# Logits from raw x with centred class weights, and a reordered front of the expert stages

## What was changed

The logits are computed from x itself with class weights from which their mean over the 256 values is subtracted; the division by the deviation and the shift by the maximum go into the exponential, one tile at a time, with the sum of the exponentials taken along. The scores stay undivided. Of the constants only four are made ahead of the first stage; the others follow in it. Class weights and bias are loaded once. The zeros go first in the queue, the second fetch last. Rows 0 to 7 are normalised on GpSimd, 8 to 15 on ScalarE. Choice and ranks go by quarters of 4 tiles, and the marks of the first experts by halves.

```diff
             for q in range(4):
                 ts = slice(q * NT // 4, (q + 1) * NT // 4)
                 sp.dma_start(x[:, ts, :], x_in.rearrange("(t p) m -> p t m", p=P)[:, ts, :]).then_inc(x_loaded[q], 16)
+                if q == 0:
+                    sp.dma_start(c["wcls_raw"][:, :], w_cls).then_inc(w_loaded, 16)
+            sp.dma_start(c["bias"][:, :], bias.rearrange("(a n) -> a n", a=1).to_broadcast([P, EZ])).then_inc(c["bias_loaded"], 16)
...
             step = Steps(pool, made)
             step(pool.memset(ident[:, :], 0.0))
             step(pool.memset(ident16[:, :], 0.0))
-            step(pool.memset(away16[:, :], 0.0))
...
+            step(pool.memset(zeros[:, :], 0.0))
             step.done()
...
+def late_constants(pool, c):
+    before, away16, future, own, own16, same_hi = (c[k] for k in ("before", "away16", "future", "own", "own16", "same_hi"))
+    step = Steps(pool, c["late_made"])
+    step(pool.memset(away16[:, :], 0.0))
...
+    assert step.n == LATE_STEPS
...
+            def zero(a):
                 sp.dma_start(acc_dram[a].rearrange("(p t) m -> p t m", p=P),
                              c["zeros"][:, 0:M].unsqueeze(1).to_broadcast([P, ROWS_DRAM // P, M])).then_inc(acc_zeroed, 16)
+
+            for a in range(SUMS):
+                zero(a)
+            fetch(0)
             for q in range(4):
                 ts = slice(q * NT // 4, (q + 1) * NT // 4)
-                wait_xn(sp, (q + 1) * NT // 4)
+                if (q + 1) * NT // 4 <= ON_POOL:
+                    sp.wait_ge(xn_pool, (q + 1) * NT // 4)
+                else:
+                    sp.wait_ge(xn_act, (q + 1) * NT // 4 - ON_POOL)
                 sp.dma_start(token_rows[:, ts, 0:M], xn[:, ts, :]).then_inc(xn_stored, 16)
-            fetch(1)
             for h in range(2):
                 hs = slice(h * HALF, (h + 1) * HALF)
-                sp.wait_ge(score_ready, h + 1)
+                sp.wait_ge(exp_done, (h + 1) * HALF)
                 sp.dma_start(token_rows[:, hs, M:ROW], score[:, hs, 0:E]).then_inc(score_stored, 16)
+            fetch(1)
...
+            if first:
+                late_constants(pool, c)
             pool.iota(iota_t[:, :], [[1, T]], base=0, channel_multiplier=0,
                       allow_small_or_imprecise_dtypes=True).then_inc(iota_made, 1)
+            pool.wait_ge(scale_ready, 1)
+            for t in range(ON_POOL):
+                pool.tensor_scalar(xn[:, t, :], x[:, t, :], mv[:, t, 0:1], small[:, 2, t:t + 1],
+                                   ALU.subtract, ALU.mult).then_inc(xn_pool, 1)
...
+            def exponent(q):
+                act.wait_ge(max_ready, q + 1)
+                for i in range(QUARTER):
+                    t = q * QUARTER + i
+                    nc.scalar.activation(score[:, t, :], logit_bank[q][:, i, :], ACT.Exp, bias=small[:, 9, t:t + 1],
+                                         scale=small[:, 2, t:t + 1], accum_out=small[:, 5, t:t + 1]).then_inc(exp_done, 1)
+
+            nc.scalar.activation(primed[:, :], c["spare"][:, :], ACT.Sqrt).then_inc(table_primed, 1)
+            evict(0)
+            if first:
+                act.wait_ge(cls_banked, 1)
+                nc.scalar.activation(wcls_t[:, :, :], lg[:, 0:MC, :], ACT.Copy).then_inc(cls_copied, 1)
+            for q in range(1, 5):
+                evict(q)
             act.wait_ge(var_ready, 1)
             nc.scalar.activation(small[:, 1, :], small[:, 0, :], ACT.Sqrt).then_inc(root_done, 1)
-            nc.scalar.activation(primed[:, :], c["spare"][:, :], ACT.Exp, scale=0.0).then_inc(exp_primed, 1)
-            act.wait_ge(cls_banked, 1)
-            nc.scalar.activation(wcls_t[:, :, :], lg[:, 0:MC, :], ACT.Copy).then_inc(cls_copied, 1)
-            act.wait_ge(scale_ready, 1)
-            normalize(ON_ACT[0])
-            normalize(ON_ACT[1])
-            for q in range(NT // 2):
-                evict(q)
-                if q < 2:
-                    normalize(ON_ACT[q + 2])
-                if q == 5:
-                    exponent(0)
+            act.wait_ge(table_primed, 1)
+            nc.scalar.activation(primed[:, :], c["spare"][:, :], ACT.Exp, scale=0.0).then_inc(table_primed, 1)
+            exponent(0)
+            evict(5)
             exponent(1)
+            evict(6)
+            evict(7)
+            for q in range(2, 4):
+                for t in range(ON_POOL + (q - 2) * QUARTER, ON_POOL + (q - 1) * QUARTER):
+                    normalize(t)
+                exponent(q)
...
+                if first:
+                    pe.wait_ge(x_loaded[q // 2], 16)
                 if q >= 2:
                     pe.wait_ge(xt_copied, q - 1)
                 for t in range(2):
                     for ch in range(MC):
                         ins = pe.transpose(xt_bank[q % 2][:, (t * MC + ch) * P:(t * MC + ch + 1) * P],
-                                           xn[:, 2 * q + t, ch * P:(ch + 1) * P], c["ident"][:, :])
+                                           x[:, 2 * q + t, ch * P:(ch + 1) * P], c["ident"][:, :])
                 ins.then_inc(xt_banked, 1)
-                if q == 1:
+                if first and q == 0:
+                    pe.wait_ge(cls_centred, 1)
+                    for ch in range(MC):
+                        ins = pe.transpose(lg[:, ch, :], wcls[:, ch * P:(ch + 1) * P], c["ident"][0:EZ, 0:EZ])
+                    ins.then_inc(cls_banked, 1)
...
-            for h in range(2):
-                ts = slice(h * HALF, (h + 1) * HALF)
-                keep_warm((12, 26)[h])
-                pe.wait_ge(mask_ready, h + 1)
-                pe.matmul(rank[:, ts, :], c["before"][:, :], mask16[:, ts, 0:E], start=h == 0, stop=False,
+            if first:
+                pe.wait_ge(c["late_made"], LATE_STEPS)
+            for q in range(4):
+                ts = slice(q * QUARTER, (q + 1) * QUARTER)
+                keep_warm(8)
+                pe.wait_ge(mask_ready, q + 1)
+                pe.matmul(rank[:, ts, :], c["before"][:, :], mask16[:, ts, 0:E], start=q == 0, stop=False,
...
+            def find_max(q):
+                dve.wait_ge(logits_ready, q + 1)
+                v(dve.tensor_reduce(big[:, q * QUARTER:(q + 1) * QUARTER], logit_bank[q], AX, ALU.max))
+
+            def scale_max(q):
+                qs = slice(q * QUARTER, (q + 1) * QUARTER)
+                v.done()
+                dve.scalar_tensor_tensor(shift[:, qs], big[:, qs], -1.0, inv[:, qs], ALU.mult, ALU.mult).then_inc(max_ready, 1)
+
+            if first:
+                dve.wait_ge(c["w_loaded"], 16)
+                v(dve.tensor_reduce(wcls_sum[:, 0:1], wcls_raw[:, :], AX, ALU.add))
+                v.done()
+                v(dve.tensor_scalar(wcls_sum[:, 1:2], wcls_sum[:, 0:1], 1.0 / M, None, ALU.mult))
+                v.done()
+                dve.tensor_scalar(wcls[:, :], wcls_raw[:, :], wcls_sum[:, 1:2], None, ALU.subtract).then_inc(cls_centred, 1)
...
+            def add_bias(q):
+                dve.wait_ge(exp_done, (q + 1) * QUARTER)
+                for t in range(q * QUARTER, (q + 1) * QUARTER):
+                    v(dve.scalar_tensor_tensor(biased[:, t, :], bias[:, :], den[:, t:t + 1], score[:, t, :],
+                                               ALU.mult, ALU.add))
+                v.done()
+
+            def choose(q):
+                qs = slice(q * QUARTER, (q + 1) * QUARTER)
+                for t in range(q * QUARTER, (q + 1) * QUARTER):
                     v(dve.max(top8[:, t, :], biased[:, t, :]))
                 v.done()
-                for t in range(h * HALF, (h + 1) * HALF):
+                for t in range(q * QUARTER, (q + 1) * QUARTER):
                     v(dve.match_replace(left[:, t, :], top8[:, t, :], biased[:, t, :], -3e38))
                 v.done()
-                dve.tensor_tensor(mask16[:, hs, :], biased[:, hs, :], left[:, hs, :], ALU.not_equal).then_inc(mask_ready, 1)
-
-            dve.wait_ge(w_loaded, 32)
+                dve.tensor_tensor(mask16[:, qs, :], biased[:, qs, :], left[:, qs, :], ALU.not_equal).then_inc(mask_ready, 1)
+
+            if first:
+                dve.wait_ge(c["bias_loaded"], 16)
+            scale_max(0)
+            find_max(1)
+            scale_max(1)
+            add_bias(0)
             choose(0)
+            find_max(2)
+            scale_max(2)
+            add_bias(1)
             choose(1)
+            find_max(3)
+            scale_max(3)
+            add_bias(2)
+            choose(2)
+            add_bias(3)
+            choose(3)
...
-            mark_hi(0)
-            mark_lo(0)
-            mark_hi(1)
+            for ts in (slice(0, HALF), slice(HALF, NT)):
+                mark_hi(0, ts)
+                mark_lo(0, ts)
+            position(slice(EG, E), 2)
             spread_out(0)
             index(0)
+            mark_hi(1)
+            dve.wait_ge(group_ready, 2)
             mark_lo(1)
+            dve.wait_ge(iota_made, 1)
             spread_out(1)
             index(1)
```

(203 more changed lines are left out.)

14 lines of the change are left out of this document (removed).

## The computation

```python
x = x + 0.5 * ffn(layernorm(x)); x = x + attention(layernorm(x)); x = x + 0.5 * ffn(layernorm(x))
def ffn(xf):
    scores = softmax(xf @ w_cls.T)                # 64 classes: 32 experts, 32 empty ones
    _, idx = top_k(scores + bias, 8)
    w = take(scores, idx); w = w / (w.sum() + 1e-20) * 1.5
    # each of 32 experts takes its first 128 chosen tokens in the order of the tokens
    y = (silu(buf @ gate) * (buf @ up)) @ down
    return (w_routed * y).sum() * (1 + w_empty.sum())
```

## Baseline

| what | value |
|---|---|
| time, median of 3 runs | 1668.99 us (1666.9 to 1669.96) |
| the profiled execution's own time | 1669.19 us |
| its span | 1667.1 us |
| PE busy | 1528.7 us (92%) |
| DVE busy | 1267.7 us (76%) |
| ACT busy | 984.5 us (59%) |
| POOL busy | 384.3 us (23%) |
| DMA, mean rate over the span | 52 GB/s |

### Its profile

One profiled execution on the slowest core, in us unless ns is written; L12 is line 12 of the kernel. 1 busy time (PEld: TensorE's weight loads), 2 busy tenths in 40 slices (PEclk: granted clock), 3 DMA queues, 4 the chain that ended last, 5 costly groups with the idle time before them and its releaser, 6 DMA issues. The chain is left out here.

```text
span 1667.1 us, 29190 instructions
## 1 busy us (share of the span) xinstructions
PE 1528.7 (92%) x9302; PEld 1281.8 (77%) x9302; DVE 1267.7 (76%) x2853; ACT 984.5 (59%) x2444; POOL 384.3 (23%) x323
## 2 busy tenths in 40 slices
PE   7793799999998999999989999999999999998890
PEld 4692578888887888888878888888788888875690
DVE  6664887878777878788778788787888787867554
ACT  2121676666766676766766766666767677652230
POOL 1684502020205020202140202011301012000782
PEclk9797899999999999999999999999999999999895
DMA  9787200000000000000000000000000000009788
GB/s 309 203 226 172 89 7 1 6 0 6 0 14 3 7 1 6 0 6 7 7 2 7 1 6 3 3 7 7 1 7 4 3 3 0 1 3 297 207 198 226
DMA packets 85474, 85.87 MB, mean 52 GB/s; under 512 B 8448, under 2 KB 82304, under 8 KB 85376
## 3 DMA queue, kind: packets, MB, share of 16 engines
q1 hardware_dynamic: 74240, 67.87, 12.9%
q0 software_dynamic: 11136, 16.78, 5.3%
HBM read 56.82 MB, written 27.82 MB: 51 GB/s over the span
## 5 line engine op out<-in xcount | busy, mean ns | idle before, releaser
L1249 PE MATMUL at_o<-at_pt,at_vv 128*128 128x512 f32 (+3 forms) x1920 | 496.1, 380 | 5.9 <-DVE at_pt L1397 5.4
L1222 PE MATMUL at_s<-at_kt,at_qt 128*128 128x512 f32 (+3 forms) x1920 | 480.8, 376 | 12.9 <-ACT at_prob L1124 7.7
L1131 ACT ACTIVATE at_pt<-at_t 128x512 fp32r<-128x512 f32 (+3 forms) x640 | 339.0, 537 | 234.3 <-PE at_t L1238 231.7
L1124 ACT ACTIVATE at_prob<-at_s,at_neg_max 128x512 f32<-128x512 f32 (+3 forms) x640 | 396.9, 627 | 114.2 <-DVE at_neg_max L1379 96.1
L1397 DVE TENSOR_TENSOR at_pt<-at_t,at_pt 128x512 fp32r<-128x512 f32 (+3 forms) x640 | 381.8, 606 | 106.6 <-ACT at_pt L1131 104.0
L1374 DVE TENSOR_REDUCE at_row_max<-at_s 128x1 f32<-128x512 f32 (+2 forms) x576 | 345.3, 618 | 80.7 <-PE at_s L1222 77.0
L1222 PEld LDWEIGHTS at_s<-at_kt,at_qt 128*128 128x128 f32 x1920 | 322.1, 190 | 55.6 <-ACT at_prob L1124 12.2
L1249 PEld LDWEIGHTS at_o<-at_pt,at_vv 128*128 128x128 f32 x1920 | 314.8, 190 | 53.0 <-DVE at_pt L1397 12.9
L1238 PE MATMUL at_t<-ident,at_prob 128*128 128x128 f32 x2176 | 330.2, 274 | 1.3 <-DVE at_vv L1364 1.3
L1067 POOL TENSOR_TENSOR at_swapped<-at_swapped,at_sin 128x512 f32<-128x512 f32 x80 | 107.0, 1337 | 946.9 <-ACT at_swapped L1101 946.6
L1238 PEld LDWEIGHTS at_t<-ident,at_prob 128*128 128x128 f32 x2176 | 262.8, 141 | 53.8 <-issue 2.2
(11 more groups left out here) (198 smaller groups left out, 1391.7 us busy)
## 6 DMA issues: line engine op xcount, KB each, us to landing
ffn_wgu<-in_L_ffn_w_gate_up_dram SPq DMA_DIRECT2D x16, 1024.0 KB, 6.8
ffn_acc_dram<-zeros SPq DMA_DIRECT2D x6, 2176.0 KB, 17.4
ffn_acc<-ffn_acc_dram SPq DMA_DIRECT2D x24, 512.0 KB, 8.7
ffn_wd<-in_L_ffn_w_down_dram SPq DMA_DIRECT2D x16, 512.0 KB, 8.8
ffn_row_dram<-ffn_xn SPq DMA_DIRECT2D x8, 512.0 KB, 7.8
x<-in_L_attn_x_dram SPq DMA_DIRECT2D x4, 512.0 KB, 5.7
at_wq_raw<-in_L_attn_w_aq_dram SPq DMA_DIRECT2D x16, 128.0 KB, 2.1
at_wo_raw<-in_L_attn_w_ao_dram SPq DMA_DIRECT2D x16, 128.0 KB, 2.0
```

Source lines behind the costliest of these rows:

```text
L1124: nc.scalar.activation(prob[(a // NB) % 2][:, a % NB, k0:k1], score_bank(a, ch)[:, 0:k1 - k0], ACT.Exp, bias=neg_max[:, a % STATS:a % STAT ...
L1131: nc.scalar.activation(pt[:, item_no(i, j) % SLOTS, 0, c0:], t_bank[bank_of(kind, (what, which))][:, c0:], ACT.Copy).then_inc(t_hi, 1)
L1222: ins = pe.matmul(out, qt[:, qi, a * P:(a + 1) * P], kt[:, ki, k0:k1], start=m == 0, stop=m == 2 and ch < i)
L1249: ins = pe.matmul(o_bank[:, c0:], vv[:, vi, j, :], pt[:, slot, pi, c0:], start=m == 0 and j == 0, stop=m == 2 and j == NB * (i + 1) - 1)
```

## Expected

The transfer queue was taken to end each expert stage's opening. About 7 us in the first stage and 5.4 in the second make 12, less 2 for the fetch beside the gathers: 10 us saved, 1659 us (1653 to 1664.5).

## On the chip

Run time stayed within half a per cent, down by 0.27%.

The changed kernel takes 1665.03 us (median of 20 runs, 1662.65 to 1666.37) against 1669.18 us of the kernel before (20 runs beside it): 0.9973 times the time, with a 95% interval of 0.9967 to 0.9979, or 4.15 us less. The profiled execution took 1666.37 us at a span of 1664.6 us, so it is the slowest of the 20; its span is 2.5 us shorter than before.

The account below looks back on a forecast made before the run.

Parts of the forecast that it names:

- The first front: First expert stage's opening, up to the first gather: shorter constants block (some 2.7 us) and loads already issued gain about 7 us.
- The second front: Second expert stage's opening, up to the first gather: class loads gone and weight fetch behind the scores, about 5.4 us.
- The queue sets the end of the front, not the compute: Before each stage's first gather: the transfer queue ends last, after logits, choice and positions, and sets the gain.
- The compute chain: Logits, choice and positions before the first gather: should shorten by 7 to 9 us, more than the queue's 5.4 us.
- 2 us off for the fetch beside the first gathers: At the first gathers: the second weight fetch now runs beside them, so 2 us come off the saving.
- Slower, because GpSimd's rows come late: Normalising before the score store: late GpSimd and ScalarE work empties the queue, each stage loses 2 us, 1673 us; slower 0.06.
- Which nothing later takes back, since the rest of each stage only starts earlier: After the first gathers: the rest of each stage only starts earlier, so the 10 us saving stays whole.

## Review

### Why the prediction missed

The forecast was 1659 us (1653 to 1664.5): 10 us saved. The change measured 1665.03 us, 4.15 us saved, so faster as forecast but outside the range and by less than half of what was forecast. The two fronts gave 10.5 us up to the first transposes on gathered rows, about what was forecast; the attention between them, which the change does not touch, took 5.9 us of it back, as its loop's code came to stand at a worse place of TensorE's stream of instructions.

- **The first front, forecast to gain about 7 us**, by a shorter block of constants and the second weight fetch behind the scores: right. The first gather starts 7.04 us earlier (43.60 instead of 50.64 us), 3.49 of it because the queue's work for the stage starts at 4.64 instead of 8.13 us. That every engine started only at 8.18 us was read from one row, of VectorE; GpSimd made the constants and the queue loaded x ahead of it.
- **The second front, forecast to gain 5.4 us on the transfer queue**: right in kind, a little more in size. From the first transfer of the stage to its first gather it takes 37.02 us instead of 43.24, 6.2 us less: 5.1 up to the issue of the last score store, and 1.2 because this store lands in 7.02 instead of 8.19 us.
- **The queue sets the end of the front, not the compute**: right in the changed kernel. The first indices are ready 4.7 us ahead of the gather in the first stage and 2.3 us in the second. With the fetch put back ahead of the scores in a kernel whose loop start was shifted to where it had been, the time rose by 5.3 us, and the first gather came 4.2 us later. The compute chain was forecast 7 to 9 us shorter; it is 6.6 us shorter in the second stage (34.54 instead of 41.16 us from the queue's first transfer to the first indices), which costs nothing as the queue is last. In the second stage the margin is thin: in the profile of the changed kernel with 20 idle TensorE instructions added, the first gather (1528.93 us) waited for the indices, ready at 1528.06, and not for the scores.
- **2 us off for the fetch beside the first gathers**: near. From the gather to the first transposes it takes 4.30 and 4.45 us instead of 3.03 and 2.94: 2.8 us for the two stages together.
- **Slower, because GpSimd's rows come late**: this did not happen. In the first stage GpSimd needs 9.73 us for its eight row tiles and ends at 26.60 us, 0.4 us ahead of the queue's first store of rows at 27.00, which needs only four of them.
- **"Which nothing later takes back, since the rest of each stage only starts earlier": this step failed.** In the attention, which the change does not touch, 5.9 us are lost. The change left TensorE 61 instructions fewer ahead of the attention's loop over the groups of heads, so that the loop's start came to stand shortly ahead of a cut in the stream of instructions, the end of a piece that is fetched as a whole. At each of the loop's two jumps back, TensorE now waits twice: 2.65 and 2.10 us at the first, 2.28 and 1.52 at the second, where before it waited once at each, 2.42 us at the first and 2.77 at the second. The changed kernel's lead over the kernel before shrank by 3.6 us at the first jump and by 2.4 at the second. The waits make 3.4 us of these 6.0; the rest is put down to the granted clock, not shown apart, which stays at the lower level (1.2 GHz) about 6.7 instead of 3.4 us around the first jump and 6.8 instead of 3.4 around the second.

This cause is shown from both sides. The changed kernel with 61 idle instructions added to TensorE ahead of the attention took 1659.28 us (0.9941 of the kernel before, 0.9925 to 0.9958), which is the forecast; 20 sufficed (1659.62 us), and 4 did not (1666.18 us). The kernel before with 195 added, which puts the loop's start 256 instructions (61 and 195) behind its place in the changed kernel, took 1676.17 us instead of 1668.67 and showed the double wait after the same three matmuls. The double wait came with three instruction transfers in 14 us around the first jump, the single one with two. That the attention merely began earlier is ruled out, as it did so with 61 and 20 idle instructions too (first write of `at_ot` at 217.35 and 217.84 us, 218.17 in the changed kernel, 222.08 before).

The Trainium skill, "Runtime: NRT & Kernel Launch", section "Instruction fetch mechanics", says that instructions come in 16 KiB blocks of 256, fetched ahead in sequence, and that a jump to a place outside the blocks at hand waits for a fetch. The traces agree: a shift by 256 less 61 brought the pattern back, and in the changed kernel's page one queue's instruction transfers (packets, MB, share) are about 16 KB each:

```profile
q8 instruction: 51, 0.84, 0.2%
```

Between the first stage's first transposes and the attention the changed kernel's profile loses 1.9 us more. This is no effect of the change: from the first to the last expert it takes 2.3 us longer than before (82.58 against 80.30 us), the kernel with 61 idle instructions, which is the same up to there, takes 80.32, and the old kernel with 195 takes 82.50. These times go with the granted clock between 66 and 100 us, 0.85 in the two long ones and 0.95 in the two short ones (0.90 and 81.4 us with 20 idle instructions); why it differs from one execution to another is open.

### What to carry to other kernels

A change of the number of instructions ahead of a loop moves the loop's start in the engine's stream, and that alone was worth 6 us in 1665 here, more than the change itself showed. When untouched code gets slower, compare milestones on both sides of each jump back first; a second gap there with "issue" as its cause, just behind the loop's first instructions, was such a cut here. Idle instructions where the engine waits anyway move it (20 were enough here, 4 were not). So time a change with the loop's start at the same place before judging it.

### What the runs showed of the hardware

- A jump back of TensorE over the groups' loop (about 2,170 instructions, a matmul as two) was followed by a gap of 2.2 to 2.8 us in every run. The loop over heads inside it (1,012 instructions) jumps back without such a gap: between 200 and 1490 us the waits hold no "issue" gap outside the group jumps, and from 300 to 460 us, within one group, the kernel before has no instruction transfer at all.
- The second gap, where it came within the loop's first matmuls, was 1.5 to 2.3 us long. Around the first jump the clock was at its lower level for 6.7 us in the changed kernel, with two gaps; with one gap it was 3.4 us in the kernel before and none with 20 instructions added.
- GpSimd normalised a row tile (128x256 f32) in 1.22 us (9.73 us for eight); a tile took 0.59 us on ScalarE and 0.41 us on VectorE in the kernel before.
